# A graph-attention layer in six chunks: sigmoid by exp and reciprocal, tails in an interleaved order, two tiles loaded first

## What was changed

The chunks are 8, 8, 8, 4, 2 and 2 blocks. Masks have eight buffers instead of four, and a mask piece covers all blocks of a chunk for one source block: 2 pieces of 1024, 4 of 512 or 8 of 256 elements a tile. VectorE's and ScalarE's steps of several chunks' tails are interleaved by two tables. The sigmoid is computed as 1 / (1 + exp(-v)). Centring subtracts a broadcast mean and leaves relu to ScalarE's copy; the sums of squares move from GpSimd to VectorE. The loads of tiles 0 and 1 stand first in GpSimd's program, tile 2 waits for the first quarter of x, and the other three quarters of x are issued behind the weights. Output stores wait for the last mask. The first 24 of the 64 mean products (12 blocks, two products each in the trace) move from ahead of the first tile into the loop over chunk 0.

```diff
+CHUNK = [8, 8, 8, 4, 2, 2]
+PER = [TILE // (P * n) for n in CHUNK]
+COUNT = [NB // j for j in PER]
-MASKS = 4
-MEAN_EARLY = 12
+MASKS = 8
...
-WIDE_STAGES = {5: [0], 6: [1], 8: [2], 9: [3], 10: [4], 13: [5], 14: [6], 15: [7, 8]}
-SLIM_STAGES = [
-    {2: [0], 3: [1], 4: [2, 3, 4], 6: [5], 7: [6, 7, 8]},
-    {1: [0], 2: [1], 3: [2], 4: [3], 5: [4], 6: [5], 7: [6, 7]}]
+WIDE_TAIL = {5: [0], 6: [1], 8: [2], 9: [3], 10: [4], 12: [5], 13: [6], 14: [7], 15: [8, 9]}
+AFTER_TILE = {(c, k): [(c - 1, stage) for stage in stages] for c in (1, 2) for k, stages in WIDE_TAIL.items()}
+AFTER_TILE |= {
+    (3, 1): [(2, 0)], (3, 2): [(2, 1)], (3, 3): [(2, 2)], (3, 4): [(2, 3), (2, 4)], (3, 6): [(2, 5)],
+    (3, 7): [(2, 6)],
+    (4, 0): [(2, 7), (3, 0), (3, 1)], (4, 1): [(2, 8), (2, 9), (3, 2)], (4, 2): [(3, 3), (3, 4)],
+    (4, 3): [(3, 5), (4, 0)],
+    (5, 0): [(4, 1), (3, 6)], (5, 1): [(4, 2), (3, 7), (4, 3), (4, 4)], (5, 2): [(3, 8), (3, 9), (4, 5)],
+    (5, 3): [(4, 6), (4, 7), (4, 8), (4, 9)] + [(5, stage) for stage in STAGES]}
...
             load_x(0)
-            load_x(1)
             eng.dma_start(wa[:, :], w_att).then_inc(att_in, 16)
             eng.dma_start(a2s[:, :], a2).then_inc(att_in, 16)
-            load_x(2)
             eng.wait_ge(zero_done, 1)
             eng.dma_start(wg[1:P, 1:P], w_gcn).then_inc(gcn_in, 16)
-            load_x(3)
+            for g in range(1, XG):
+                load_x(g)
+            eng.wait_ge(masked, TILES)
...
             if 5 in stages:
-                for h, blocks in enumerate(halves_of):
-                    eng.wait_ge(tail_act, ab + A[f"sig{h}"])
-                    if h == 1 or not lean:
-                        square_sums(sig, "ssq", blocks)
+                eng.wait_ge(ta, ab + A["ex"])
+                step(eng.tensor_scalar(out=yo, in0=yo, scalar1=1.0, scalar2=None, op0=ALU.add))
+                own("one_x")
+                step(eng.reciprocal(sigo, yo))
+                own("sig")
+                square_sums(sigo, "ssq", halves_of[1] if lean else range(n))
...
-                    for b in blocks:
-                        ins = eng.activation(sig[:, b, :], y[:, b, :], ACT.Sigmoid, scale=s["f"][:, b:b + 1])
+                for b in range(n):
+                    ins = eng.activation(yo[:, b, :], yo[:, b, :], ACT.Exp, scale=s["f"][:, b:b + 1])
...
+            for tile in range(2):
+                load(tile)
             eng.memset(ident[:, :], 0.0).then_inc(ident_done, 1)
...
-            eng.wait_ge(x_in[2], 16)
-            for u in range(QN):
-                load(2 * u)
-                load(2 * u + 1)
-                B = slice(u * QB, (u + 1) * QB)
-                eng.wait_ge(z_done, u + 1)
-                eng.tensor_tensor(sqz[:, B, :], z[:, B, :], z[:, B, :], op=ALU.mult).then_inc(sqz_done, 1)
+            eng.wait_ge(x_in[0], 16)
+            load(2)
...
-                for b in range(g * GB, (g + 1) * GB):
-                    ins = eng.tensor_scalar(out=z[:, b, :], in0=xs[:, b, :], scalar1=c["mean"][:, b:b + 1], scalar2=0.0,
-                                            op0=ALU.subtract, op1=ALU.max)
+                for u in (2 * g, 2 * g + 1):
+                    B = slice(u * QB, (u + 1) * QB)
+                    eng.tensor_tensor(z[:, B, :], xs[:, B, :], c["mean"][:, B].to_broadcast([P, QB, D]),
+                                      op=ALU.subtract).then_inc(z_done, 1)
...
-                step(eng.tensor_reduce(out=c["zq"][:, G], in_=sqz[:, G, 1:D], axis=AX.X, op=ALU.add))
+            for b in range(NB):
+                ins = eng.scalar_tensor_tensor(out=junk[:, b, 1:D], in0=z[:, b, 1:D], scalar=0.0, in1=z[:, b, 1:D],
+                                               op0=ALU.max, op1=ALU.mult, accum_out=c["zq"][:, b:b + 1])
...
-            mean_products(0, MEAN_EARLY)
-            eng.wait_ge(wide_done, 1)
...
-                if MEAN_EARLY + 2 * k < NB:
-                    mean_products(MEAN_EARLY + 2 * k, MEAN_EARLY + 2 * k + 2)
+                mean_products(2 * k, 2 * k + 2)
...
+            for c_i in range(1, CHUNKS):
+                before = c_i - 1
+                for k in range(COUNT[c_i]):
+                    if k == (1 if c_i < 3 else 0):
+                        tail_tensor(eng, CHUNK[before], OFFSET[before], main[before])
```

More of the change, by code:

```diff
@@ L30 @@
 TILE = 2048
[L31 to L37, removed]
+CHUNK = [8, 8, 8, 4, 2, 2]
+CHUNKS = len(CHUNK)
+FIRST = [sum(CHUNK[:c]) for c in range(CHUNKS)]
+PER = [TILE // (P * n) for n in CHUNK]
+COUNT = [NB // j for j in PER]
+TILE0 = [sum(COUNT[:c]) for c in range(CHUNKS)]
+TILES = sum(COUNT)
+OFFSET = [0, 0, 0, 8, 0, 2]
+ROOM = 12
+WIDE_N = 3
+WT = 16
 SLOTS = 20
-MASKS = 4
-MEAN_EARLY = 12
-UNITS = 2 * WIDE_N + SLIM_N
+MASKS = 8
+UNITS = 8
+SLIM_B = 4
 QB = HALF // P
@@ L100, in build, with by_block @@
         masks = sb("masks", [P, MASKS, TILE], bf16)
-        mask = masks[:, :, :].rearrange("p s (h j i) -> p s h j i", h=2, j=2)
-        rawv = raw[:, :, :].rearrange("p s (h j i) -> p s h j i", h=2, j=2)
-        arena = masks[:, 2:MASKS, :].rearrange("p s n -> p (s n)").bitcast(f32)
+        def by_block(ring, slot, c):
+            return ring[:, slot, :].rearrange("p (j i) -> p j i", j=PER[c])
+        arena = masks[:, MASKS - 2:MASKS, :].rearrange("p s n -> p (s n)").bitcast(f32)
         used = [0]
@@ L146, in build @@
         wide = sb("wide", [P, 1], i32)
-        small = {n: sb("s_" + n, [P, WIDE_B], f32) for n in
+        small = {n: sb("s_" + n, [P, ROOM], f32) for n in
                  ["rden", "q", "u", "m", "w", "acosh", "ryn", "f", "ssq", "ns",
                   "ln2", "e2", "re2", "quot2", "root2", "rn", "en", "ren", "diff", "F", "hsum"]}
[L150 to L155, removed]
+        sp = sb("sp", [P, 2, ROOM], f32)
+        sp_e = sb("sp_e", [P, 2, ROOM], f32)
+        sp_r = sb("sp_r", [P, 2, ROOM], f32)
+        sp_s = sb("sp_s", [P, 2, ROOM], f32)
+        rawG = z[:, 0:8, :].rearrange("p b d -> p (b d)").bitcast(i32).rearrange("p (j i) -> p j i", j=2)
         eG = z[:, 8:16, :].rearrange("p b d -> p (b d)").rearrange("p (j i) -> p j i", j=2)
         fillG = z[:, 16:24, :].rearrange("p b d -> p (b d)")
-        mixG = sqz[:, 0:16, :].rearrange("p b d -> p (b d)")
+        mixG = masks[:, 0:2, :].rearrange("p s n -> p (s n)").bitcast(f32)
         pG = mixG[:, 0:HALF].rearrange("p (b j) -> p b j", b=SLIM_B)
@@ L177, in build @@
         tpG = [acc[0][:, 0, :], acc[0][:, 1, :], acc[1][:, 0, :], acc[1][:, 1, :]]
-        wide_banks = [[acc[c % 2][:, h, :] for h in range(2)] for c in range(WIDE_N)]
-        slim_bank = [acc[1][:, i, :] for i in range(SLIM_N)]
+        sums = [acc[c % 2][:, :, :].rearrange("p h i -> p (h i)") for c in range(WIDE_N)]
+        sums += [acc[1][:, 0, :], acc[1][:, 1, 0:2 * P], acc[0][:, 0, 0:2 * P]]
         x_in = [sem(f"x_in{g}") for g in range(XG)]
@@ L225, in build @@
         lo_done = sem("lo_done")
-        tail_dve = sem("tail_dve")
-        tail_act = sem("tail_act")
-        tail_mm = sem("tail_mm")
+        tail_dve = [sem(f"tail_dve{c}") for c in range(CHUNKS)]
+        tail_act = [sem(f"tail_act{c}") for c in range(CHUNKS)]
+        tail_mm = [sem(f"tail_mm{c}") for c in range(CHUNKS)]
+        g_dve = sem("g_dve")
+        g_act = sem("g_act")
+        g_z = sem("g_z")
         g_raw = sem("g_raw")
@@ L251, in _ @@
             load_x(0)
-            load_x(1)
             eng.dma_start(wa[:, :], w_att).then_inc(att_in, 16)
             eng.dma_start(a2s[:, :], a2).then_inc(att_in, 16)
-            load_x(2)
             eng.wait_ge(zero_done, 1)
             eng.dma_start(wg[1:P, 1:P], w_gcn).then_inc(gcn_in, 16)
-            load_x(3)
-            def store(chunk, first, blocks, step="o1"):
-                eng.wait_ge(tail_dve, NV * chunk + V[step])
-                B = slice(first, first + blocks)
-                eng.dma_start(out_blocks[:, B, :], xs[:, B, :]).then_inc(stored, 16)
[L265 to L271, removed]
+            for g in range(1, XG):
+                load_x(g)
+            eng.wait_ge(masked, TILES)
+            for c in range(CHUNKS):
+                eng.wait_ge(tail_dve[c], V["o1"])
+                B = slice(FIRST[c], FIRST[c] + CHUNK[c])
+                eng.dma_start(out_blocks[:, B, :], xs[:, B, :]).then_inc(stored, 16)
+            eng.wait_ge(stored, 16 * CHUNKS)
             eng.wait_ge(wide_done, 1)
@@ L276, in _, with unit, stored_rows @@
                 eng.dma_start(xs[:, :, :], x_blocks).then_inc(x_again, 16)
[L278 to L285, removed]
+                def unit(u, pieces):
+                    with eng.Fori(0, WT) as k:
+                        eng.wait_ge(g_free, u * WT + k + 1)
+                        for q in range(2):
+                            eng.dma_start(rawG[:, :, q * 256:(q + 1) * 256], pieces(k, q)).then_inc(g_raw, 16)
+                    stored_rows(u)
+                def stored_rows(u):
+                    eng.wait_ge(g_dve, u * NV + NV)
```

(197 more changed lines are left out.)

191 lines of the change are left out of this document (70 added, 121 removed).

## The program it belongs to

```python
h = relu(layernorm(x))                 # x: 4096 x 128
lx = logmap0(h)                        # arccosh, norm
Wx = lx[:, 1:] @ W_gcn
h  = logmap0(proj(expmap0([0, Wx]))) @ W_att
e  = h @ a[:128] + (h @ a[128:]).T
att = softmax(where(adj > 0, e, -9e15), axis=1)   # adj: 4096 x 4096, int32
emb = proj(elu(att @ h))
out = x + expmap0(sigmoid(logmap0(emb)))
```

## Where the time went without the edit

| quantity | before |
|---|---|
| time, median of 3 runs | 199.17 us (199.0 to 200.37) |
| time of the profiled execution | 199.33 us |
| its span | 197.3 us |
| TensorE busy | 146.5 us (74%) |
| VectorE busy | 145.0 us (74%) |
| ScalarE busy | 84.9 us (43%) |
| GpSimd busy | 46.1 us (23%) |
| adjacency loads | 64 issues, 512 KB each as written, 25.8 us from issue to landing (median) |
| mask operations | 160, waited 24.9 us for TensorE |
| TensorE products with the mask | waited 7.4 us for masks |

### Profiler output for the unedited kernel

One profiled execution on the slowest core, in us unless ns is written; L12 is line 12 of the kernel. 1 busy time (PEld: TensorE's weight loads), 2 busy tenths in 40 slices (PEclk: granted clock), 3 DMA queues, 4 the chain that ended last, 5 costly groups with the idle time before them and its releaser, 6 DMA issues.

```text
span 197.3 us, 2614 instructions
## 1 busy us (share of the span) xinstructions
PE 146.5 (74%) x733; PEld 82.9 (42%) x746; DVE 145.0 (74%) x578; ACT 84.9 (43%) x298; POOL 46.1 (23%) x83
## 2 busy tenths in 40 slices
PE   0268780019999999999999999999999645898000
PEld 0158770009556554464444464444463313344000
DVE  0999999868665777428969828969757686987762
ACT  2043579106930000116592107592246960575470
POOL 2399970001523222322333322320000000000000
PEclk9999998555599999999999999999999999999655
DMA  5799999999999999999999999999999999900101
GB/s 171 254 196 212 213 214 215 214 213 213 214 213 213 213 214 213 213 213 214 213 213 213 222 256 212 213 213 213 224 252 213 213 213 223 241 21 0 53 0 60
DMA packets 11090, 38.08 MB, mean 193 GB/s; under 512 B 1472, under 2 KB 1856, under 8 KB 11072
## 3 DMA queue, kind: packets, MB, share of 16 engines
q0 software_dynamic: 9216, 33.56, 85.0%
q1 hardware_dynamic: 1856, 4.33, 6.2%
HBM read 69.34 MB, written 2.10 MB: 362 GB/s over the span
## 4 chain that ended last, share of the span: by engine, by line
PE 58%; DVE 28%; ACT 8%; DMA 2%; issue 2%; DVEq 0%; ACTq 0%
PE acc L971 49%; DVE z L560 6%; PE spare L959 5%; PE Z L489 4%; DVE masks L553 3%; DVE masks L580 2%; DMA xs<-in_x_dram 2%; DVE masks L715 2%; DVE y L346 2%; DVE masks L546 2%; DVE sqH L611 2%; DVE xs L328 1%; ACT L475 1%; ACT E L448 1%; ACT y L467 1%
## 5 line engine op out<-in xcount | busy, mean ns | idle before, releaser
L971 PE MATMUL acc<-masks,split 128*128 128x512 bf16 x499 | 114.4, 383 | 8.2 <-DVE masks L715 7.4
L971 PEld LDWEIGHTS acc<-masks,split 128*128 128x128 f16 x512 | 50.2, 100 | 66.7 <-DVE masks L715 10.4
L715 DVE TENSOR_SCALAR masks<-raw,w_bf 128x1024 bf16<-128x1024 bf16 (+1 forms) x160 | 59.6, 428 | 24.9 <-PE acc L971 24.9
L503 POOL DMA_DIRECT2D raw<-in_adj_t_dram x64 | 36.9, 578 | 82.6 <-DVE masks L715 74.6
L440 ACT ACTIVATE accS<-acc,hmean 128x512 f32<-128x512 f32 (+1 forms) x10 | 5.5, 599 | 25.1 <-PE acc L971 25.1
L444 ACT ACTIVATE E<-Z,s_rden 128x128 f32<-128x128 f32 x32 | 8.8, 380 | 17.3 <-DVE s_rden L336 17.3
L448 ACT ACTIVATE E<-y 128x127 f32<-128x127 f32 x44 | 13.0, 296 | 5.7 <-DVE y L346 5.7
L959 PEld LDWEIGHTS spare<-c_gr,H 128*128 128x128 f32 x64 | 11.7, 253 | 1.7 <-issue 0.3
L950 PE MATMUL misc<-ident,masks 128*1 128x128 f32 x1 | 0.4, 372 | 14.4 <-DVE masks L677 14.4
L560 DVE TENSOR_SCALAR z<-xs,masks 128x128 f32<-128x128 f32 x32 | 10.9, 423 | 0.1
L959 PE MATMUL spare<-c_gr,H 128*128 128x1 f32 x64 | 10.6, 281 | 0.0
(11 more groups left out here) (132 smaller groups left out, 133.2 us busy)
## 6 DMA issues: line engine op xcount, KB each, us to landing
raw<-in_adj_t_dram POOLq DMA_DIRECT2D x64, 512.0 KB, 25.8
xs<-in_x_dram SPq DMA_DIRECT2D x4, 512.0 KB, 5.3
out_dram<-xs SPq DMA_DIRECT2D x3, 512.0 KB, 7.8
out_dram<-xs SPq DMA_DIRECT2D x1, 256.0 KB, 2.0
out_dram<-xs SPq DMA_DIRECT2D x2, 128.0 KB, 2.0
wa<-in_w_att_dram SPq DMA_DIRECT2D x1, 64.0 KB, 4.4
masks<-in_w_gcn_dram SPq DMA_DIRECT2D x1, 63.0 KB
masks<-in_a_dram SPq DMA_DIRECT2D x1, 0.5 KB, 4.7
```

The lines of the kernel that those rows point to most:

```text
L503: eng.dma_start(raw[:, tile % SLOTS, :], adj_t[tile]).then_inc(raw_in[tile % SLOTS], 16)
L715: ins = eng.tensor_scalar(out=mask[:, tile % MASKS, h, j, :], in0=rawv[:, s, h, j, :], scalar1=0.0, scalar2=w_bf[:, b:b + 1], op0=ALU.is_g ...
L971: ins = nc.tensor.matmul(banks[h], part[:, b, :], m, start=(part is hi and b == 0), stop=(part is lo and b == NB - 1))
```

## Timing with the edit

Slower: a run takes 21.8% more time than it did.

The change makes the kernel slower: 244.92 us (median of 4 runs, 241.49 to 248.25) against 199.1 us, a ratio of 1.218 with a 95% interval of 1.207 to 1.228. The profiled execution of the changed kernel took 248.25 us, at a span of 246.5 us.

What follows compares the result with a forecast made beforehand. TensorE was taken to set the pace up to 143.7 us, VectorE from there to 180.6. 199.2 + 24 (last stretch) - 3 (beginning) - 3 (last tail) = 217 us, range 204 to 226.

Steps and rivals of the forecast that it cites:

- The step that failed: Start of the kernel: issuing tile loads earlier buys nothing, since tiles land well ahead of their use; no cost was priced.
- the whole beginning of the kernel: 24 early mean products, 5.2 us, leave the path, return as 2 us in the loop; with earlier centring, 3 us gained.
- The reciprocal: VectorE's sigmoid in each chunk's tail: about 6.2 ns an element, some 6.4, 3.2 and 1.6 us for eight, four, two blocks.
- The last stretch: From 143.7 us on, where VectorE sets the pace: tail steps, narrower masks and an extra chunk add 24 us.
- reciprocals and additions: VectorE work standing ahead of masks near the end: 12.5 us for chunks 2, 3 and 4.
- narrow pieces, one more tail and waits: Last eight tiles' eight-piece masks 3.5 us more, extra chunk's small operations about 4, boundary and ScalarE waits some 4.
- the two middle chunks absorb their reciprocals: In the two middle chunks, VectorE's slack and the eight mask buffers were expected to absorb the reciprocal.
- the mean products moved into the loop: 24 early mean products, 5.2 us at the half clock, were to come back as 2 us inside the loop.
- The shorter last tail: End of the kernel: two blocks instead of four, no 1.28 us table loads, but a reciprocal; 3 us gained.

## Review

### Why the slowdown was foreseen and its size was not

The prediction was 217 us; 244.92 was measured, above its range of 204 to 226.

**The step that failed** is the one that said the earlier loads buy nothing because tiles land well ahead of their use, and that put the whole beginning of the kernel at 3 us gained. It asked only what the tiles gain, and not what they do to the transfers beside them. The main cause of the miss, and about half of the slowdown, is there: the two tiles issued as GpSimd's first instructions are moving before W_gcn does, so its 127 short rows are not through when the other tiles follow; they take turns with long tile packets and need 25.8 us instead of 3.0, and the last rows of three quarters of x wait behind them in the same queue. The last quarter is in use at 45.8 us, and the products with the mask start at 73.66 us instead of 50.15. With only these two loads put behind the first quarter of x, the changed kernel took 221.11 us, about 22 us less. With all tile loads left where they are and only W_gcn issued ahead of them on GpSimd's queue, it took 222.19 us.

Before, the 127 rows of W_gcn at 27 ns each make 3.4 us, about the 3.0 us that they took: they moved as if all stood in one line. The Trainium skill's page "DMA: Bandwidth & Descriptors" (section "Why a DMA increments its semaphore by 16 and not by 1") says that a transfer of 127 rows issued from SyncE goes to a single engine of 16, since 127 has no larger divisor up to 16. The trace agrees with that in the 3.0 us, and in x: of each quarter's 128 rows exactly eight, a sixteenth, moved only after the last row of W_gcn. It doesn't record the engine of a packet. The same page (section "Queues, rings and completion order") says that an engine alternates between queues packet by packet, a packet holding some 9 to 17 descriptors; here the alternation is seen, but most of the last rows go one by one, 0.34 us apart, with time for one tile packet of about 324 ns between two rows.

**The order of the loads also made three quarters of x late.** They were in use 3.8 us apart (38.3, 42.05, 45.84 us). If each engine carries 8 of a quarter's 128 rows, and each row of 172 ns takes its turn with a tile packet of 324 ns, that is 4.0 us, an estimate from the packets of this trace; most of the eight late rows of a quarter started 0.47 us apart. The other 120 rows of each quarter had all started by 27.0 us, so the 24 rows behind W_gcn cost some 18 us (27.0 to 45.0, an estimate). That the other rows were late too goes with SyncE, which took 12.56 us to issue the three quarters, against 1.39 us with W_gcn out of its queue; the reason stays open.

**The reciprocal was sized right.** The prediction read 6.2 ns an element from reciprocals of 16 and 64 elements in the kernel before and expected 6.4, 3.2 and 1.6 us for 8, 4 and 2 blocks; 6.55, 3.35 and 1.75 were measured. The Trainium skill's page "VectorE: DVE Perf Modes" (section "First, the fixed hardware budget") says that reciprocal runs as an iterative division with a repeat count of 8; the trace does not show the steps, but it agrees in that the reciprocal takes 6.55 us where an addition over the same 1024 elements takes 0.69. With the reciprocal left out the changed kernel took 235.91 us, 9 to 9.5 less, and 9.8 us of the stretch between the W_att product of chunk 2 and the last mask product were gone.

**The last stretch** was expected to grow by 24 us, and grew by 24.0 (36.9 to 60.9 us between the W_att product of chunk 2 and the last mask product). That the sum came out so exactly is in part luck. Its terms were 12.5 us for reciprocals and additions and 11.5 for narrow pieces, one more tail and waits; leaving the reciprocals out, with a multiplication in their place, gave 9.8 us back, and 14.2 remained. In that remainder is a cost that the prediction did not have: TensorE's mean granted clock, 1.00 there before, was 0.82, and still 0.92 with the reciprocals left out. That the two middle chunks absorb their reciprocals also held: from the first mask product to the W_att product of chunk 2 there are 95.9 us instead of 93.5, and 2 of them were expected for the mean products moved into the loop.

**The gains** were smaller than priced. The beginning would have gained: with the two tiles moved back behind the first quarter of x, the mask products start at 46.38 us, 3.8 earlier than before, and 2.3 are left at the W_att product of chunk 2; 3 were predicted. The shorter last tail was put at 3 us and brought 0.7 (16.7 to 16.0 us): the reciprocal of 1.75 us and the addition before it stand in it one after the other.

**What remains.** With the two loads put back and the reciprocal left out, 208.8 us were measured, still 4.4% over the kernel before. In that run the last stretch took 51.5 us against 36.9, and TensorE waited 13.0 us for masks there. VectorE was busy 40.4 us of it, against 28.4 before. Eight mask pieces a tile (4.3 us more busy time of VectorE), one more tail ahead of the last masks, the order of the steps and the lower clock (1.7 us on the last 16 products) are the candidates; which of them weighs how much stays open.

### What to carry to other kernels

When a load is moved earlier, ask first which other transfers will now share the DMA engines with it, and in which order they stand in their queue: a small transfer of short rows can delay everything behind it. Let such a transfer go ahead of bulk traffic, as in the two edits that repaired this kernel's beginning; moving it to another queue without putting it ahead was not tried. An operation that costs several times the usual per element can be priced from its small instances in the trace, and work on an engine with slack is only free where its order leaves the next engine's input unaffected.

### What was not expected of the hardware

A transfer of 63 KB took 25.8 us from first to last row beside tile traffic that moved about 215 GB/s, and 3.0 us without it; each row itself took 27 to 40 ns, 27 before. And the mean granted clock of TensorE in the last stretch was lower, 0.82 in the changed kernel against 1.00 before (169 to 231 us and 144 to 181 us of the two spans). It fell to the lower of its two levels (1.2 instead of 2.4 GHz) there for the first time while TensorE waited 7.1 us for masks behind the reciprocal of chunk 2. The last 16 products of 256 columns took 3.61 us, where the same number took 1.93 us for an earlier tile of those chunks in the run with both edits (the two tile loads put back and the reciprocal left out).
